# Experts phase: order of bias products and logits, routing and outputs interleaved, root and exponential ahead of gates, weights written twice by VectorE

**Profile.** The page is one execution under the profiler, slowest core; times in us unless marked ns, Lnnn a source line. Parts: engine busy times, 40 slices in busy tenths (PEclk is TensorE's granted clock), DMA queues, the critical chain, the costliest instruction groups (busy, mean ns, idle before and its releaser), DMA issues. The chain is left out here.

```text
span 3342.4 us, 46695 instructions
## 1 busy us (share of the span) xinstructions
PE 2989.7 (89%) x12946; PEld 1597.7 (48%) x12946; DVE 2740.3 (82%) x7143; ACT 2266.7 (68%) x5953; POOL 1587.3 (47%) x1165
## 2 busy tenths in 40 slices
PE   3999999999999996999999999999999999367786
PEld 1666666666666663444444444444444444222222
DVE  1999999999999995667968878796878879667776
ACT  6787888888888752755766758575775756376663
POOL 3898999989999882001212121111211220035665
PEclk9999999999999998999999999999999999578987
DMA  6455555554555425353745547373644735425543
GB/s 200 155 174 179 163 164 173 158 179 153 173 168 185 139 79 168 90 181 95 200 144 171 160 134 218 111 208 117 171 165 141 208 120 134 148 87 214 212 175 154
DMA packets 272022, 532.17 MB, mean 159 GB/s; under 512 B 32648, under 2 KB 132744, under 8 KB 248976
## 3 DMA queue, kind: packets, MB, share of 16 engines
q1 hardware_dynamic: 245584, 422.17, 39.8%
q10 hardware_dynamic: 15168, 71.34, 7.7%
q0 software_dynamic: 11008, 35.66, 3.1%
HBM read 401.07 MB, written 128.02 MB: 158 GB/s over the span
## 5 line engine op out<-in xcount | busy, mean ns | idle before, releaser
L1015 PE MATMUL acc<-xh,wq 128*128 128x512 f16 x4096 | 1204.5, 381 | 46.3 <-DVE x_first L1677 17.2
L1015 PE MATMUL acc<-xl,wq 128*128 128x512 f16 x2048 | 758.8, 380 | 0.0
L1243 ACT ACTIVATE unused<-c_first,minus_guess 128x256 bf16<-128x256 f32 x1024 | 505.2, 495 | 282.6 <-DVE minus_guess L1551 221.1
L1015 PEld LDWEIGHTS acc<-xh,wq 128*128 128x128 f16 x4096 | 399.9, 98 | 531.5 <-DVE x_first L1677 22.1
L944 POOL DMA_DIRECT2D c_first<-ctx_pairs x120 | 66.4, 554 | 859.3 <-DVE mk L1602 848.8
L1015 PEld LDWEIGHTS acc<-xl,wq 128*128 128x128 f16 x2048 | 200.8, 98 | 243.1 <-issue 2.5
L423 PEld LDWEIGHTS bu<-m_iz,zf 128*128 128x128 f32 x2048 | 282.4, 193 | 53.1 <-issue 39.0
L423 PE MATMUL bu<-m_iz,zf 128*128 128x128 f32 (+2 forms) x2048 | 297.0, 304 | 7.8 <-POOL zf L272 7.8
L442 PE MATMUL bx<-m_ic,pf 128*128 128x256 f32 x1024 | 238.7, 387 | 34.3 <-POOL pf L336 34.3
L442 PEld LDWEIGHTS bx<-m_ic,pf 128*128 128x128 f32 x1024 | 191.4, 192 | 69.0 <-POOL pf L336 45.0
L2136 PE MATMUL lw<-x,rt 128*66 128x512 f32 x256 | 142.9, 712 | 71.4 <-DVE x L2348 71.4
(11 more groups left out here) (351 smaller groups left out, 7127.6 us busy)
## 6 DMA issues: line engine op xcount, KB each, us to landing
wq<-w_split SPq DMA_DIRECT2D x512, 256.0 KB, 3.1
x_first<-x SPq DMA_DIRECT2D x16, 2048.0 KB, 7.6
c_first<-ctx SPq DMA_DIRECT2D x64, 512.0 KB, 6.6
xt<-xT SPq DMA_DIRECT2D x64, 512.0 KB, 6.0
x_pairs<-xo SPq DMA_DIRECT2D x64, 512.0 KB, 3.2
c_first<-ctx_pairs POOLq DMA_DIRECT2D x128, 256.0 KB, 4.6
x<-xn_pairs SPq DMA_DIRECT2D x32, 1024.0 KB, 6.9
out_pairs<-ost SPq DMA_DIRECT2D x32, 1024.0 KB, 4.8
```

The costliest lines, as they stand in the source:

```text
L1015: return pe.matmul(acc[b][:], ws[(WQ * o + k // CK) % WR][:, k % CK, a, :], x[:, k, :], start=start, stop=False)
L1243: act.activation(signs[:, u // 2, t] if n == COUNTS - 1 else unused[u % 2][:], ct[k % CR][:, t], ACT.Sign, bias=guess[q % 2][:, u:u + 1], ...
```

**Timings so far.**

- measured, median of 3: 3347.52 us
- profiled execution: 3344.23 us, span 3342.4 us
- TensorE matmul busy: 2989.7 us (89%)
- VectorE busy: 2740.3 us (82%)
- ScalarE busy: 2266.7 us (68%)
- GpSimd busy: 1587.3 us (47%)
- 3080 to 3120 us: TensorE, VectorE, ScalarE, GpSimd busy: 33.34, 30.88, 24.53, 27.15 of 40 us
- 3080 to 3120 us: mean granted TensorE clock: 0.89

**Reference program.**

```python
# x: 16 sequences of 256 tokens of 2048 numbers
x = x + xattn0(layernorm(x), ctx, ctx)        # autocorrelation attention
x = x + ffn0(layernorm(x), ...)               # 2048 x 2048 layer with low-rank parts
x = x + xattn1(layernorm(x), ctx, ...)        # channel gates by a mask of ctx
# the last step, "experts": E = 64, K_TOP = 8
logits = flat @ router_weight.T + router_bias
scores = softmax(logits)
topk_w, topk_idx = top_k(scores, 8)
w_sum = topk_w.sum(-1)
w_dense = zeros(T, E) with topk_w at topk_idx
out = flat * w_sum + w_dense @ expert_bias    # flat = layernorm(x)
x = x + out
```

**Change tried.** On TensorE, the logits are summed by halves (two tiles) and not by chunks (four), the bias products of a pair stand earlier or later among them, and products 12 to 15 come after the transposes of the logits. On ScalarE, the root and the exponential stand ahead of gates 2 and 3 of the next pair, and gates 3 come last in the pair. On VectorE, outputs 12 to 15 move into `routing`, and each of the four threshold products writes the weights twice, side by side, where ScalarE made the second copy; that copy and its semaphore are gone.

```diff
+            def logits(i, s, h):
+                pe.wait_ge(x3_ok, NH * i + h + 1)
+                if h == 0 and least(i, 1):
                     pe.wait_ge(lg_ok, i)
-                for k in range(c * CK, (c + 1) * CK):
+                for k in range(h * HK, (h + 1) * HK):
                     pe.matmul(lw[0:A, :], rt[:, k, :], xr[s][:, k, :], start=k == 0, stop=False)
...
-                pe.wait_ge(wd2_ok, i + 1)
+                pe.wait_ge(wd_ok, QT * (i + 1))
...
                 squares(i, 1)
-                logits(i, s, 2)
+                logits(i, s, 4)
                 biases(0, 1, 2)
+                logits(i, s, 5)
+                logits(i, s, 6)
                 biases(3, 4, 5)
-                logits(i, s, 3)
                 if not is_last(i):
                     deviation(i + 1, 1 - s, u + s)
+                logits(i, s, 7)
+                biases(6, 7, 8)
                 squares(i, 2)
-                biases(6, 7, 8)
+                biases(9, 10, 11)
                 squares(i, 3)
-                biases(9, 10, 11, 12, 13, 14, 15)
                 pe.wait_ge(lg_ok, i + 1)
...
                 mm.then_inc(tr_mm, 1)
+                biases(12, 13, 14, 15)
                 if not is_last(i):
                     logits(i + 1, 1 - s, 0)
                     logits(i + 1, 1 - s, 1)
                     squares(i + 1, 0)
+                    logits(i + 1, 1 - s, 2)
+                    logits(i + 1, 1 - s, 3)
                 weights(i, s)
...
                 act.activation(lgs[:], lw[0:A, :], ACT.Copy).then_inc(lg_ok, 1)
                 if follows:
-                    gates(i + 1, 1 - s, 2)
                     squares(i + 1, 1 - s, 0)
-                    gates(i + 1, 1 - s, 3)
                 act.wait_ge(var_ok, i + 1)
                 act.activation(r4[:], r4[:], ACT.Sqrt, bias=eps[:]).then_inc(std_ok, 1)
                 act.wait_ge(arg_ok, i + 1)
                 act.activation(sc[:], lt[:], ACT.Exp).then_inc(exp_ok, 1)
                 if follows:
+                    gates(i + 1, 1 - s, 2)
                     squares(i + 1, 1 - s, 1)
-                act.wait_ge(wd_ok, QT * (i + 1))
-                act.activation(wd[:, :, 1, :], wd[:, :, 0, :], ACT.Copy).then_inc(wd2_ok, 1)
...
                 act.activation(w_hi[s][E:A, :], po[(KT * s + 2) % RING][E:A, :], ACT.Copy).then_inc(wds_ok, 1)
+                if follows:
+                    gates(i + 1, 1 - s, 3)
...
                 dve.tensor_tensor(lt[:], raw[:, :, 0:E], lm[:], ALU.subtract).then_inc(step_ok, 1)
+                outputs(12, 13)
                 if not is_last(i):
                     x3(i + 1, 1 - s, u + s, 2)
+                outputs(14, 15)
...
                 for q in range(QT):
-                    dve.scalar_tensor_tensor(wd[:, q, 0, :], sc[:, q, :], top[:, q, TOP - 1:TOP], sc[:, q, :], ALU.is_ge, ALU.mult).then_inc(wd_ok, 1)
+                    twice = sc[:, q, :].unsqueeze(1).broadcast_to([P, 2, E])
+                    dve.scalar_tensor_tensor(wd[:, q, :, :], twice, top[:, q, TOP - 1:TOP], twice, ALU.is_ge, ALU.mult).then_inc(wd_ok, 1)
...
                 outputs(0, 1, 2)
                 x3(i, s, u, 7)
-                outputs(3, 4, 5, 6)
+                outputs(3, 4, 5)
                 ahead(0)
-                outputs(7, 8, 9)
+                outputs(6, 7, 8)
                 ahead(1)
...
-                outputs(10, 11, 12, 13, 14, 15)
-                routing(i, s, u)
+                outputs(9, 10, 11)
+                routing(i, s, u, outputs)
```

More of the change, by code:

```diff
@@ L1959, in gates_and_experts_phase @@
         (k_in, k_set, rsum_mm, rsum_ok, g_ok, dev_mm, u_ok, x3_ok, sq_ok, half_ok, sq0_mm, lg_mm, lg_ok, tr_mm, step_ok, var_ok, std_ok, arg_ok, exp_ok, wd_ok,
-         wd2_ok, wt_mm, both_ok, low_ok, wds_ok, rw_ok, ex_ok, ex_mm, e_hi_ok, e_lo_ok, ab_mm, a1_ok, prod_ok, bias_mm, out_ok) = map(sem, (
+         wt_mm, both_ok, low_ok, wds_ok, rw_ok, ex_ok, ex_mm, e_hi_ok, e_lo_ok, ab_mm, a1_ok, prod_ok, bias_mm, out_ok) = map(sem, (
              "k3_in", "k3_set", "rsum_mm", "rsum_ok", "g3_ok", "dev3_mm", "u3_ok", "x3_ok", "sq3_ok", "sq3_half", "sq0_mm", "lg_mm", "lg_ok", "tr_mm", "step_ok", "var4_ok", "std4_ok", "arg_ok", "exp_ok", "wd_ok",
-             "wd2_ok", "wt3_mm", "w_both_ok", "w_low_ok", "wds_ok", "rw_ok", "c_parts_ok", "c_parts_mm", "e_hi_ok", "e_lo_ok", "ab_mm", "a1_ok", "prod_ok", "bias_mm", "out_ok"))
+             "wt3_mm", "w_both_ok", "w_low_ok", "wds_ok", "rw_ok", "c_parts_ok", "c_parts_mm", "e_hi_ok", "e_lo_ok", "ab_mm", "a1_ok", "prod_ok", "bias_mm", "out_ok"))
         (shift_in, fy_ok, y_mm, y_ok, halo_mm, halo_ok, tap_ok, sum_ok, mu_mm, mu_ok, cen_ok, zsq_ok, zvar_mm, zstd_ok,
@@ L2129, in bias @@
                 pe.matmul(po[(KT * s + k) % RING][:], e_lo[:, k * P:(k + 1) * P], w_hi[s][:], start=False, stop=True).then_inc(bias_mm, 1)
-            def logits(i, s, c):
-                pe.wait_ge(x3_ok, NH * i + CH * (c + 1))
-                if c == 0 and least(i, 1):
+            def logits(i, s, h):
+                pe.wait_ge(x3_ok, NH * i + h + 1)
+                if h == 0 and least(i, 1):
                     pe.wait_ge(lg_ok, i)
-                for k in range(c * CK, (c + 1) * CK):
+                for k in range(h * HK, (h + 1) * HK):
                     pe.matmul(lw[0:A, :], rt[:, k, :], xr[s][:, k, :], start=k == 0, stop=False)
@@ L2200, in _ @@
             logits(0, 0, 1)
+            logits(0, 0, 2)
             squares(0, 0)
+            logits(0, 0, 3)
             pairs(pe, pair, tail)
@@ L2248, in pair @@
                     gates(i + 1, 1 - s, 1)
+                if not least(i, 1):
+                    act.wait_ge(k_in, 64)
+                    act.activation(e_hi[:], eb, ACT.Copy, scale=B_UP).then_inc(e_hi_ok, 1)
                 act.wait_ge(lg_mm, i + 1)
@@ L2252, in pair @@
                 act.activation(lgs[:], lw[0:A, :], ACT.Copy).then_inc(lg_ok, 1)
-                if not least(i, 1):
-                    act.wait_ge(k_in, 64)
-                    act.activation(e_hi[:], eb, ACT.Copy, scale=B_UP).then_inc(e_hi_ok, 1)
                 if follows:
-                    gates(i + 1, 1 - s, 2)
                     squares(i + 1, 1 - s, 0)
-                    gates(i + 1, 1 - s, 3)
                 act.wait_ge(var_ok, i + 1)
@@ L2361, in low_weights, with routing @@
                 dve.scalar_tensor_tensor(w_both[s][E:P, :], rw_ps[E:P, :], W_UP, w_both[s][E:P, :], ALU.mult, ALU.subtract).then_inc(low_ok, 1)
-            def routing(i, s, u):
+            def routing(i, s, u, outputs):
                 bc = lambda m: m[:].unsqueeze(2).broadcast_to([P, QT, E])
```

**Predicted.** A chain through VectorE, TensorE and VectorE was taken to set the pair's period; 6.9 + 0.9 - 0.3 - 1.3 - 0.8 = 5.4 us, six times 32 us, plus 4 and 1: 37 us, giving 3311 us (3299 to 3329).

**Outcome.** Change in run time: -0.26%.

The kernel after takes 3338.51 us, the median of 16 runs (3334.0 to 3342.15), beside 3347.05 us for the kernel before on the same chip (16 runs, the three behind the 3347.52 us among them). The ratio is 0.9974, with a 95% interval of 0.9968 to 0.9981: faster by 0.26%, or about 8.5 us, where 3311 us was predicted. The profiled execution took 3338.62 us, with a span of 3336.8 us.

A forecast was written before the change was run, and what follows sets the result against it.

The forecast's parts named there:

- the two waits of outputs: VectorE idles 5.30 us before output 6 and 1.58 us before output 0 for TensorE; both should go, 6.9 us a pair.
- The wait of 5.41 us for the root: In the first pair this wait goes, less the new wait for gates 3: about 4 us gained.
- the first pair: First of the last phase's eight pairs of sequences: about 4 us gained.
- the six periods: Six periods of a pair in the last phase, each to lose 5.4 us: 32 us.
- the last: Last pair of the phase, bound by GpSimd's products: about 1 us gained.
- Gates 3: Now after the weights on ScalarE and read by x3 of half 6: a new wait of about 1.3 us.
- The transposed logits: They come just after output 11, where outputs 12 to 15 covered them before: a new wait of about 0.8 us.
- Writing the weights twice: VectorE's four threshold products wait for GpSimd and not for elements, so twice the width should add about 0.3 us.
- only where VectorE is not the limit: ScalarE's copy of the weights leaves the chain, which was said to matter only in that case; no size given.
- gain 0.9 us a pair: GpSimd's later second halving moves away from the threshold products in perhaps half of the pairs: 0.9 us on average.
- One of the ways in which the prediction could end slower: Wider threshold products each catch a GpSimd operation, 2.3 us apiece: about 3365 us; slower in all had chance 0.03.

**Why the prediction missed by 27 us.**

**VectorE was the engine to watch, and its waits for TensorE went: right.** The prediction took 6.9 us a pair for the two waits of outputs (VectorE's additions to the results of a pair) on TensorE's bias products. With the new order all such waits fell from 51.7 to 1.1 us in the phase. The wait of 5.41 us for the root in the first pair went as well. The forecast gave 32 us to the six periods (a period is the time of one pair), 4 us to the first pair and 1 us to the last; the traces show 2.1, 4.0 and 0.9 us. So the whole miss lies in the periods. The size for the first pair is in part luck, as three stalls of 2.3 us stood in that pair too.

**The new waits: both too large.** Gates 3, the factors for x that ScalarE now makes last in a pair, were put at 1.3 us a pair; VectorE waited 0.20 us for them. The transposed logits, which VectorE needs right after output 11, were put at 0.8 us; the only wait there was 0.27 us, for GpSimd's product ahead of outputs 10 and 11.

**Writing the weights twice: right as an operation, wrong as a step in the schedule.** Four threshold products took 1.14 us at double width, against 0.87 us at single width in the last pair before: 0.27 us, as said. But with the copy put back on ScalarE and the writes narrow again the kernel took 3305.65 us, 33 us below the kernel after (3338.51 us). The prediction held that the copy mattered "only where VectorE is not the limit"; here dropping it, and lengthening the threshold products, moved VectorE's small operations and GpSimd's work onto each other.

**The step that failed: the stall was carried over for one group of operations only.** The prediction saw in the kernel before that four threshold products took 2.60 us beside a halving on GpSimd (its sum of the two halves of a squared chunk) and 0.87 us without, and called it a wait for GpSimd. It then asked only whether these four would meet GpSimd again, and expected to gain 0.9 us a pair. It did not ask which other VectorE operations have all their inputs in SBUF, and where GpSimd's halving, made later by the same change, and its products, released earlier, would fall. The threshold products did get free of GpSimd, 1.14 us in every pair, so that step gave more than the 0.9 us. In their place five others were caught in each pair but the last: three dependent operations on 128x4 elements, `c_sum`, `c_sum` and `c_hi` (2.33, 2.27 and 2.27 us where they take 0.16 to 0.17 us alone), the product of mean and row sums, `lm` (2.45 for 0.42), and the square of the mean (0.85 for 0.16). That is 9.1 us a pair, against 1.7 us for the threshold products and 0.3 us for the square before. This is the main cause of the measured outcome: the change took some 7 us of idle time out of each period and put as much back as stalls inside VectorE's operations, so that a period went from 47.57 to 47.22 us.

**The runs that show it.** With nothing added to the kernel after but two waits on GpSimd, which let the three small operations pass first, the kernel took 3302.64 us. With the products of mean and row sums and the square also reading one input from PSUM, it took 3279.76 us, 2% below the kernel before. Together that is 59 us that the stalls had cost, more than the 37 us that were predicted as the whole gain. The chain of waits named GpSimd's products and ScalarE's gates as the largest shares; with gates 3 moved ahead, off that chain, the kernel took 3342.12 us, no faster at all. And with GpSimd's work unchanged the two waits and the inputs from PSUM brought a period down to 38.71 us, from 47.22. So neither the order on ScalarE nor the amount of GpSimd's work set the period.

**What held the operations.** The first `c_sum`, with both inputs in SBUF, took 2.33 us beside the halving and 0.16 us without it; `r`, with one of its two inputs in PSUM, took 0.16 us beside a product. The Trainium skill, page "SBUF — State Buffer", section "Who interferes with whom", states that a VectorE instruction with two SBUF inputs contends with a GpSimd instruction that reads SBUF, and the page's "Summary: rules for kernel authors" that the second one to issue "fully blocks" until the first finishes. The traces agree. `c_hi`, with one SBUF input and its output in SBUF, took 2.27 us beside a product and 0.17 us alone. The section "Who interferes with whom" of that page of the Trainium skill says as well that a `tensor_scalar` can enter a 2-port mode and then contend with GpSimd. The trace fits that, though no run shows in which mode `c_hi` ran.

**The range.** The stated range ended at 3329 us, 9.5 us short of the measured time. One of the ways in which the prediction could end slower had each threshold product caught by a GpSimd operation, at 3365 us. The kind of cost was the right one, the operations were not; the range and the chance of 0.93 for faster rested on a list of stalls that was not complete.

**What to carry to other kernels.**

Where VectorE and GpSimd run side by side, list every VectorE operation whose tensor inputs all lie in SBUF, and put that list, not only the one that stalls today, against GpSimd's operations in the new order. Here such an operation was held for the whole rest of a GpSimd operation of 2.35 us, though 0.16 us was its own length, and a chain of three dependent ones paid this three times (2.33, 2.27 and 2.27 us). The stall is counted as busy time: it showed in a group's mean time (2.0 us against 0.16 us in the kernel before) and not in the list of waits. It was avoided by letting the small operations pass first (two waits on GpSimd gave 36 us), and by taking one input from PSUM (19 us more between the profiled spans, 23 us between the medians).

**What the runs showed of the hardware.**

The stall did not depend on the size of the operation: one of 128x4 elements took 2.27 us and one of 128x256 took 2.45 us, 2.1 and 2.0 us more than their own lengths, each to the end of a GpSimd operation of 2.35 us.

It works in both directions. In each of seven pairs the halving that came up behind the held product `lm` took 2.50 to 2.56 us, where the others took about 2.35 us. In the one at 3110.76 us, `lm` ended at 3111.08 us, 0.3 us after the halving had started, and the halving ended 0.18 us later than with its usual length.

A quarter of a microsecond decided whether two of the stalls came. The first `c_sum` started 0.04 us behind the halving in the kernel after and was held, in each of seven pairs; with narrow threshold products and ScalarE's copy put back it started 0.22 us ahead, the second 0.02 us ahead, and neither was held, in each pair alike, because the pairs repeat one schedule. That kernel was 33 us faster; how much of this the copy gave was not separated.
